# Self attention's start and the place of the mask: a smaller first transfer, an early table load, a bank for the first queries, the bias after the mask

## The chip, the cores and the metric

One core of a Trainium2 chip runs the whole kernel. The metric is the device time of one execution in microseconds; lower is better. TensorE (PE) multiplies, VectorE (DVE), ScalarE (ACT) and GpSimd (POOL) do the elementwise work, SyncE (SP) issues most transfers. Each engine has its own queue and takes it in order; between engines semaphores carry the order.

## The reference

A decoder layer on x of 32 sequences with 64 tokens each and 256 features, in float32, with a layer norm (no scale or shift) after each of three parts:

```
x = layernorm(x + self_attention(x))       # 16 heads of 16, causal
x = layernorm(x + cross_attention(x, ctx)) # 32 query heads of 8, 8 key/value heads
x = layernorm(x + experts(x))              # 64 experts, top 6 of a softmax, 176 wide; one shared of 352
```

In self attention the scores of a head, for query s and key t, are (q k^T + slope * (t - s)) / 4, then 30 * tanh(scores / 30), masked where t comes after s, then softmax, times the values, then the output projection with Wo and bo. Queries, keys and values have biases as well. The change touches that first line alone.

## The kernel before

The 2048 tokens are 16 tiles of 128 tokens (two sequences each). Self attention, cross attention and the expert part follow each other. For each engine the work is written out by hand as steps i of a software pipeline: `self_step(i, r)` exists once each for TensorE, VectorE and ScalarE and runs i from -4 (TensorE, ScalarE) or -3 (VectorE) up to 15 or 16. `there(i, s)` says whether tile i + s exists. What stands in one step belongs to several tiles, and the order inside it is the order of the engine's queue.

The projections go by pairs of tiles (256 tokens). `keys_of(p)` (L703) multiplies both chunks of the keys of pair p into PSUM bank 2, `queries_of(p)` (L712) the first chunk of queries into the same bank, so it waits (`qk_ev`) for ScalarE to have emptied the keys. The second chunk of queries and the values (`values_of`, L719) use bank 3. They need x turned (features by tokens), `xT_sb`, which SyncE brings in four transfers of 512 tokens (`columns_in`, L301). SyncE's queue starts with wk, then the first of these, wq, bq, bk, wv and so on. Before its first step ScalarE waits for the small biases (`l_bqk`), `heads`, `vinit` and `dinit`.

For one tile the work goes as follows:
- TensorE `scores_of` (L736, L747) into banks 0 and 1; VectorE L1106 adds the slopes' bias, into `prob`; ScalarE tanh (L555) and exp (L558); VectorE multiplies by the causal mask (L1133);
- TensorE probs times values (L777) into bank 4 or 5, with the sum of each head in one column more; VectorE reciprocal (L1125) and product (L1127) into `ctxn`; TensorE turns it (L806) into bank 6; ScalarE empties that (L563) into `ctxnT`;
- TensorE output projection (L820) into bank 7; VectorE adds x (L1143), takes mean and variance (L1145, L1147), GpSimd takes the root (L105 to L109), VectorE scales (L1137).

In step i the queues hold, in this order:
- VectorE: L1106 for tile i+1; in even steps L1113 (second chunk of queries of a pair); in step -1 the output bias (L1118: `bo_sb` plus the product of bv and Wo, which TensorE has put into bank 4, L813) and its addition to the first rows of x (L1087, `with_bias`); L1125 and L1127 for tile i; L1133 for tile i+1; L1137 for tile i-1; L1143, L1145 and L1147 for tile i; in steps 1, 5 and 9 another `with_bias`.
- ScalarE: tanh and exp for tile i+1, L563 for tile i, then keys (L521, even steps) or queries (L529, four instructions, odd steps), and values (L538).
- TensorE: probs times values of tile i, keys or queries (L699), the turning (L806), in odd steps the second chunk of queries (L699), the values (L730), the output projection, and the scores of tile i+2.

`masked`, `exped`, `ctx_n`, `ctx_t` and `relc` are semaphores of these hand-overs. `relc` counts the output bias (1) and the `with_bias` additions; TensorE waits for `relc` 1 ahead of its first probs times values, since bank 4 held the bias product.

Of the kernel before, what the change touches and what calls it, by code (L numbers as in the profile page):

```python
# [18 lines left out]
ALU = mybir.AluOpType  # L19
ACT = mybir.ActivationFunctionType  # L20
# [5 lines left out]
P = 128  # L26
D = 256
KC = D // P
B, S = 32, 64
T = B * S  # L30
NT = T // P
H, HD = 16, 16
# [29 lines left out]
def wait(eng, sem, value):  # L62

    if isinstance(value, int) and value <= 0:
        return
    eng.wait_ge(sem, value)
# [45 lines left out]
def decoder(nc, x, xT, ctxT, ctx, wqT, wkT, wvT, woT, bq, bk, bv, bo, slopes, gwT, wgu, wdn, wsgu, wsda, wsdb, out):  # L112
    with ExitStack() as stack:
        def sb(name, shape, dt=F32):
            return stack.enter_context(nc.sbuf_tensor(name, shape, dt))

        def sem(name):
            return stack.enter_context(nc.semaphore(name))
# [6 lines left out]
        ps = stack.enter_context(nc.psum_tensor("ps", [P, 8, N512], F32))  # L125
# [5 lines left out]
        xT_sb = sb("xT_sb", [P, KC, T])  # L131
        share = xT_sb[:, :, :].rearrange("p c t -> p (c t)").rearrange("p (i d) -> p i d", i=NT)
        reg_qk = sb("reg_qk", [P, 2 * KC * T])
        PAIR = 2 * P
# [9 lines left out]
        qdiag = reg_q[:, 0:NQ].rearrange("p (r c h t) -> p r c h t", r=2, c=KC, h=QH)  # L144
# [16 lines left out]
        prob = sb("prob", [P, 2, H * S])  # L161
# [8 lines left out]
        wq_sb, wk_sb, wv_sb, wo_sb = (sb(n, [P, KC, D]) for n in ("wq_sb", "wk_sb", "wv_sb", "wo_sb"))  # L170
        bq_sb, bk_sb = sb("bq_sb", [P, KC]), sb("bk_sb", [P, KC])
        bv_sb, bo_sb = sb("bv_sb", [P, 2]), sb("bo_sb", [P, D])
        head, head2, bqh = sb("head", [P, QH]), sb("head2", [P, 2 * QH]), sb("bqh", [P, KC, QH])
        sl_sb = sb("sl_sb", [P, H])
        gw_sb = sb("gw_sb", [P, KC, NE])
# [9 lines left out]
        ident, ones, tri = sb("ident", [P, P]), sb("ones", [P, P]), sb("tri", [P, P])  # L185
        rel_i, rel, mask = sb("rel_i", [P, S], I32), sb("rel", [P, S]), sb("mask", [P, S])
# [38 lines left out]
        outr = share  # L225


        l_xT = [sem(f"l_xT{n}") for n in range(T // N512)]
        l_x = [sem(f"l_x{n}") for n in range(T // N512)]
        l_sl, l_wq, l_wk, l_bqk, l_wv, l_wo, l_ctx, l_late = (sem(n) for n in ("l_sl", "l_wq", "l_wk", "l_bqk", "l_wv", "l_wo", "l_ctx", "l_late"))  # L230
        const, vinit, xinit, relc, dinit = sem("const"), sem("vinit"), sem("xinit"), sem("relc"), sem("dinit")
# [62 lines left out]
        def there(i, shift=0):  # L294

            return not isinstance(i, int) or 0 <= i + shift < NT
# [3 lines left out]
        def _(sp):  # L300
            def columns_in(n):  # L301
                cols512 = slice(n * N512, (n + 1) * N512)
                sp.dma_start(xT_sb[:, :, cols512], xT[:, :, cols512]).then_inc(l_xT[n], 16)

            sp.dma_start(wk_sb[:], wkT).then_inc(l_wk, 16)
            columns_in(0)
            sp.dma_start(wq_sb[:], wqT).then_inc(l_wq, 16)
            sp.dma_start(bq_sb[:], bq).then_inc(l_bqk, 16)
            sp.dma_start(bk_sb[:], bk).then_inc(l_bqk, 16)
# [204 lines left out]
        def _(sc):  # L514
# [9 lines left out]
            def queries_in(p):  # L524

                sc.wait_ge(qk_mm, 2 * p + 2)
                wait(sc, sc_mm, 2 * (p - 1))
                for h in range(QH):
                    a.activation(qdiag[:, p % 2, 0, h, :], ps[:, 2, 0:PAIR], ACT.Identity,  # L529
                                 bias=bqh[:, 0, h:h + 1], scale=head[:, h:h + 1]).then_inc(qk_ev, 1)  # L530

            def v_in(j):
# [18 lines left out]
            def self_step(i, r):  # L551
# [23 lines left out]
                if there(i, 3):  # L575
                    v_in(i + 3)

            sc.wait_ge(l_bqk, 32)
            sc.wait_ge(heads, 1)
            sc.wait_ge(vinit, 3)  # L580
# [114 lines left out]
        def _(pe):  # L695
            mm = pe.matmul
            def chunk(w, c, p, bank, at_c):
                for k in range(KC):
                    last = mm(ps[:, bank, at_c * PAIR:(at_c + 1) * PAIR], w[:, k, c * P:(c + 1) * P], xT_sb[:, k, p * PAIR:(p + 1) * PAIR],  # L699
                              start=(k == 0), stop=(k == KC - 1))  # L700
                return last

            def keys_of(p):  # L703

                if p % 2 == 0:
                    pe.wait_ge(l_xT[p // 2], 16)
                wait(pe, qk_ev, EV * p)
                for c in range(KC):
                    last = chunk(wk_sb, c, p, 2, c)
                last.then_inc(qk_mm, 1)  # L710

            def queries_of(p):  # L712

                if p == 0:
                    pe.wait_ge(l_wq, 16)
                pe.wait_ge(qk_ev, EV * p + EV_K)
                chunk(wq_sb, 0, p, 2, 0).then_inc(qk_mm, 1)

            def values_of(j):  # L719

# [49 lines left out]
            def self_step(i, r):  # L770
                if there(i):
                    pe.wait_ge(masked, i + 1)
                    pe.wait_ge(v_ev, 2 * i + 2)
                    wait(pe, ctx_n, i - 1)
                    pe.wait_ge(relc, 1)
                    for h in range(H):
                        last = mm(ps[(h % 2) * S:(h % 2 + 1) * S, 4 + r, (h // 2) * 34:(h // 2 + 1) * 34],  # L777
                                  prob[:, r, h * S:(h + 1) * S],
                                  v_sb[:, i % VR, h, :, :],
                                  start=True, stop=True)  # L780
                    last.then_inc(pv_mm, 1)
                if i == NT - 3:
                    pe.wait_ge(x1_done, 2)
                    pe.wait_ge(qk_ev, EV * NT // 2)
                    pe.wait_ge(qk_dve, NT // 2)
                    pe.wait_ge(v_ev, 2 * NT)
                    for j in range(2):
                        for c in range(KC):
                            last = pe.transpose(ps[:, 2 + j, c * P:(c + 1) * P], x_sb[:, j, c * P:(c + 1) * P], ident[:])
                        last.then_inc(x1_t, 1)  # L790
                if i == NT - 2:
                    pe.wait_ge(x1_ev, 2)
                    scores(0, 0, 0)
                if i == NT - 1:
                    scores(0, 0, 1)
                if there(i, 4) and i % 2 == 0:
                    keys_of((i + 4) // 2)
                if there(i, 3) and i % 2:
                    queries_of((i + 3) // 2)
                if i == 0:  # L800
                    pe.wait_ge(const, 3)
                if there(i):
                    pe.wait_ge(ctx_n, i + 1)
                    wait(pe, ctx_ev, i)
                    for b in range(2):
                        last = pe.transpose(ps[:, 6, b * P:(b + 1) * P], ctxn[:, r, b * P:(b + 1) * P], ident[:])  # L806
                    last.then_inc(ctx_t, 1)
                if there(i, 3):
                    values_of(i + 3)
                if i == -1:  # L810
                    pe.wait_ge(l_wo, 48)
                    for q2 in range(2):
                        last = mm(ps[:, 4, 0:D], bv_sb[:, q2:q2 + 1].to_broadcast([P, P]), wo_sb[:, q2, :],  # L813
                                  start=(q2 == 0), stop=(q2 == 1))
                    last.then_inc(bo_mm, 1)
                if there(i):
                    pe.wait_ge(ctx_ev, i + 1)
                    wait(pe, o_res, i)
                    for q2 in range(2):
                        last = mm(ps[:, 7, 0:D], ctxnT[:, r, q2 * P:(q2 + 1) * P], wo_sb[:, q2, :],  # L820
                                  start=(q2 == 0), stop=(q2 == 1))
                    last.then_inc(o_mm, 1)
                if there(i, 2):
                    scores_of(i + 2)
# [225 lines left out]
        def _(ve):  # L1050
# [50 lines left out]
            def self_step(i, r):  # L1101
# [7 lines left out]
                if there(i, 2) and i % 2 == 0:  # L1109
                    p = (i + 2) // 2  # L1110
                    ve.wait_ge(v_ev, 2 * (2 * p + 1))
                    wait(ve, sc_mm, 2 * (p - 1))
                    v.scalar_tensor_tensor(qdiag[:, p % 2, 1, :, :], ps[:, 3, PAIR:2 * PAIR].unsqueeze(1).to_broadcast([P, QH, PAIR]),  # L1113
                                           bq_sb[:, 1:2], head[:].unsqueeze(2).to_broadcast([P, QH, PAIR]),
                                           ALU.add, ALU.mult).then_inc(qk_dve, 1)
                if i == -1:
                    ve.wait_ge(bo_mm, 1)
                    v.tensor_tensor(bo_sb[:], bo_sb[:], ps[:, 4, 0:D], ALU.add).then_inc(relc, 1)  # L1118
                    ve.wait_ge(relc, 1)
                    with_bias(0)  # L1120
                if there(i):
# [4 lines left out]
                    ve.wait_ge(ctx_rec, i + 1)  # L1126
                    v.tensor_tensor(ctxn[:, r, :].rearrange("p (b j e) -> p j b e", b=2, j=8), cp[:, :, :, 0:HD],  # L1127
                                    crec[:, r, :, :].unsqueeze(3).to_broadcast([P, 8, 2, HD]), ALU.mult).then_inc(ctx_n, 1)
                if there(i, 1):
                    j, q = i + 1, 1 - r  # L1130
                    ve.wait_ge(exped, j + 1)
                    pv = prob[:, q, :].rearrange("p (h s) -> p h s", h=H)
                    v.tensor_tensor(pv, pv, mask[:].unsqueeze(1).to_broadcast([P, H, S]), ALU.mult).then_inc(masked, 1)  # L1133
                if there(i, -1):
                    j = i - 1
                    ve.wait_ge(ln_rs, j + 1)
# [309 lines left out]
```

## Time and profile before

| | |
|---|---|
| three runs, us | 746.86, 747.83, 753.88 (median 747.83) |
| the profiled execution, us | 751.07, span 749.3 |
| TensorE busy | 680.0 us, 91% of the span |
| VectorE, GpSimd, ScalarE busy | 505.1, 389.5, 285.9 us |
| mean granted clock of TensorE | 0.969 |

Times in rows are microseconds from the start of the span. An instruction's row gives its start, its duration, engine, line and operands; in brackets stands how long the engine had been idle and what ended that. A row with several instructions (x4) starts with the first and lasts to the end of the last. "PEclk" is the granted clock of TensorE as a share of 2.4 GHz. At the very start of the trace it reads 1.00 where nothing is recorded yet; there the matmuls' own durations tell the clock.

### The profile page before, as it was taken

To read this page: it belongs to the slowest core of one execution; us is meant where nothing else is said; L and a number is where in the kernel's file an instruction comes from. 1 tells how busy PE (TensorE), PEld (TensorE's weight loads), DVE (VectorE), ACT (ScalarE), POOL (GpSimd) and SP (SyncE) were. 2 spreads that over 40 slices of the span, in tenths; PEclk is the share of its full clock that TensorE was granted. 3 is DMA by queue.
4 is the path that set the end of the run, shared out by engine and by line. 5 is a ranking of instruction groups with operands and counts; after the bars stand their busy time and mean duration, and the time that the engine had idled before them with its cause. 6 is when DMAs were issued, how large, how long until landed. Compare 5 with 4: busy or idle time off the path is not lost.

```text
span 749.3 us, 17628 instructions
## 1 busy us (share of the span) xinstructions
PE 680.0 (91%) x4632; PEld 460.9 (62%) x4633; DVE 505.1 (67%) x1647; ACT 285.9 (38%) x597; POOL 389.5 (52%) x510
## 2 busy tenths in 40 slices
PE   4899988798899999887999999999999999999774
PEld 3666655466557567554666666666666666666422
DVE  4678786699887888555666666666666666665516
ACT  2576663355665665620222222222222222222103
POOL 5045432126777776772556665566655555555310
PEclk9999998899999999999999999999999999999878
DMA  8633330125452522233788988989888898987883
GB/s 242 185 122 120 121 120 1 44 79 195 158 201 96 189 96 90 83 121 107 167 200 191 225 203 206 215 202 219 200 212 214 197 213 192 215 191 126 250 239 120
DMA packets 96715, 123.02 MB, mean 164 GB/s; under 512 B 11040, under 2 KB 76800, under 8 KB 96512
## 3 DMA queue, kind: packets, MB, share of 16 engines
q1 hardware_dynamic: 38608, 56.76, 22.5%
q0 software_dynamic: 23616, 30.69, 22.1%
q10 hardware_dynamic: 34416, 34.66, 17.1%
q8 instruction: 37, 0.61, 0.3%
q14 instruction: 38, 0.31, 0.1%
HBM read 71.33 MB, written 50.73 MB: 163 GB/s over the span
## 4 chain that ended last, share of the span: by engine, by line
PE 72%; DVE 11%; issue 6%; DMA 3%; ACT 3%; POOL 3%; DVEq 1%; SPq 0%; POOLq 0%; ACTq 0%
PE ps L985 19%; PE ps L1004 14%; PE ps L995 6%; PE ps L861 4%; PE ps L975 4%; PE ps L850 3%; PE ps L870 3%; PE ps L766 3%; PE ps L699 3%; PE ps L839 2%; PE ps L820 2%; PE ps L1037 2%; PE ps L730 2%; POOL rows_d L478 2%; DMA acc_d<-reg_q,toks 1%
## 5 line engine op out<-in xcount | busy, mean ns | idle before, releaser
L499 POOL DMA_INDIRECT acc_d<-reg_q,toks x132 | 207.4, 1571 | 164.8 <-DVE reg_q L1342 143.9
L985 PE MATMUL ps<-wring,reg_q 128*128 x528 | 179.2, 462 | 1.6 <-DVE reg_q L1312 1.6
L1004 PE MATMUL ps<-wring,reg_q 88*128 x528 | 135.9, 379 | 0.6 <-ACT reg_q L664 0.6
L1004 PEld LDWEIGHTS ps<-wring,reg_q 88*128 88x128 f32 x528 | 99.5, 190 | 36.7 <-issue 4.0
L478 POOL DMA_INDIRECT rows_d<-x_sb,slot x96 | 93.5, 974 | 38.2 <-issue 27.3
L985 PEld LDWEIGHTS ps<-wring,reg_q 128*128 128x128 f32 x528 | 90.6, 192 | 30.1 <-issue 2.4
L664 ACT ACTIVATE reg_q<-ps 88x256 f32<-88x256 f32 x132 | 50.2, 380 | 134.1 <-PE ps L995 113.1
L668 ACT ACTIVATE reg_q<-ps 128x176 f32<-128x176 f32 x132 | 41.9, 318 | 139.1 <-PE ps L985 139.1
L1312 DVE COPY reg_q<-ps 128x256 f32<-128x256 f32 x132 | 56.1, 425 | 49.0 <-PE ps L975 43.7
L1342 DVE TENSOR_SCALAR reg_q<-ps,wcol 128x256 f32<-128x256 f32 x132 | 63.8, 484 | 32.9 <-PE ps L1004 32.3
L1322 DVE TENSOR_TENSOR reg_q<-reg_q,ps 128x176 f32<-128x176 f32 x132 | 44.7, 338 | 47.5 <-ACT reg_q L668 47.1
L995 PE MATMUL ps<-ident,reg_q 128*88 128x128 f32 x264 | 55.6, 292 | 7.5 <-issue 4.3
L105 POOL TENSOR_SCALAR ltmp<-lmv 128x1 f32<-128x1 f32 x32 | 8.8, 274 | 98.6 <-DVE lmv L1147 76.0
L995 PEld LDWEIGHTS ps<-ident,reg_q 128*88 128x88 f32 x264 | 21.7, 122 | 50.4 <-DVE reg_q L1322 45.6
L975 PE MATMUL ps<-ident,reg_q 128*128 128x128 f32 x264 | 50.5, 274 | 0.0
L766 PE MATMUL ps<-reg_qk,x1T 64*64 64x512 f32 x256 | 37.0, 649 | 9.8 <-issue 4.3
L861 PE MATMUL ps<-reg_v,wsgu_sb 128*128 128x512 f32 (+1 forms) x96 | 44.0, 602 | 0.8 <-DVE off L1218 0.8
L850 PEld LDWEIGHTS ps<-xval,prob 128*64 128x64 f32 x1024 | 32.5, 138 | 18.4 <-ACT prob L592 16.7
L549 ACT ACTIVATE reg_v<-reg_v 128x1024 f32<-128x1024 f32 x32 | 33.7, 1054 | 19.4 <-DVE reg_v L1098 19.0
L1098 DVE TENSOR_TENSOR reg_v<-ps,xmax 128x1024 f32<-128x1024 f32 x32 | 39.2, 1224 | 1.1
L1096 DVE TENSOR_REDUCE xmax<-ps 128x16 f32<-128x1024 f32 x32 | 39.1, 1222 | 0.1
L850 PE MATMUL ps<-xval,prob 128*64 128x18 f32 x1024 | 35.7, 213 | 3.2 <-ACT prob L592 3.1
(204 smaller groups left out, 1046.6 us busy)
## 6 DMA issues: line engine op xcount, KB each, us to landing
wring<-in_wgu SPq DMA_DIRECT2D x64, 352.0 KB
reg_q<-rows_d ACTq DMA_DIRECT2D x134, 136.0 KB, 3.1
wring<-in_wdn SPq DMA_DIRECT2D x64, 176.0 KB
rows_d<-pad ACTq DMA_DIRECT2D x4, 2176.0 KB, 8.9
acc_d<-pad ACTq DMA_DIRECT2D x4, 1664.0 KB, 8.5
reg_qk<-in_ctxT SPq DMA_DIRECT2D x256, 8.0 KB
reg_qk<-acc_d SPq DMA_DIRECT2D x8, 512.0 KB, 8.3
acc_d<-reg_q,toks POOLq DMA_INDIRECT x132, 4.7
```

The lines of the kernel that those rows point to most:

```text
L478: g.indirect_dma_start(out=rows_d[:, :], out_offset=bass.IndirectOffsetOnAxis(ap=slot[:, 8 * j + k:8 * j + k + 1], axis=0), in_=x_sb[:, j, ...
L499: g.indirect_dma_start(out=acc_d[:, :], out_offset=bass.IndirectOffsetOnAxis(ap=toks[:, q:q + 1], axis=0), in_=y_sb[:, q, :], in_offset=No ...
L664: a.activation(actT[0:FH, r, :], ps[0:FH, 4 + r, 0:2 * P], ACT.Copy).then_inc(b_actT, 1)
L766: last = mm(ps[t, (2 * c if i else 2) + g, :], x1T[half, r, c, t], xkeys[r][half, c, :, t], start=True, stop=True)
L850: last = mm(ps[b * S:(b + 1) * S, 6, (8 * c + n) * 18:(8 * c + n + 1) * 18], xpT[:, c, n * P + b * S:n * P + (b + 1) * S], xval[:, 2 * i + ...
L861: last = mm(ps[0:m, bank + u, :], wsgu_sb[:, k, u * SF + f0:u * SF + f0 + m], x2T[:, k, n * N512:(n + 1) * N512], start=(k == 0), stop=(k ...
L975: last = pe.transpose(ps[:, r, c * P:(c + 1) * P], xg[:, q, c * P:(c + 1) * P], ident[:])
L985: last = mm(ps[:, 2 + r, 0:2 * F], xgT[:, r, c * P:(c + 1) * P], wring[:, bass.ds(w_slot * W_SLOT + c * 2 * F, 2 * F)], start=(c == 0), st ...
L995: last = pe.transpose(ps[0:FH, 4 + r, c * P:(c + 1) * P], act[:, r, c * FH:(c + 1) * FH], ident[:])
L1004: last = mm(ps[:, 6 + r, 0:D], actT[0:FH, r, c * P:(c + 1) * P], wring[0:FH, bass.ds(slots[0] * W_SLOT + WGU + c * D, D)], start=(c == 0), ...
L1312: v.tensor_copy(xgT[:, r, :], ps[:, r, 0:D]).then_inc(b_xgT, 1)
L1342: v.tensor_scalar(y_sb[:, q, :], ps[:, 6 + r, 0:D], wcol[:, r:r + 1], None, ALU.mult).then_inc(b_y, 1)
```

## The change

SyncE brings the first 512 tokens of turned x in two transfers of 256, with semaphores of their own (`l_pair`), and `keys_of` waits for its own half. ScalarE runs one small `Identity` on a constant ahead of its first waits. The first chunk of queries of pair 0 goes into bank 5 and doesn't wait for the keys to be emptied. The product for the output bias goes into bank 7, and the wait for `relc` 1 stands ahead of the first output projection. In VectorE's `self_step` the mask's block stands ahead of the output bias of step -1 and of the normalising of tile i.

```diff
--- before.py
+++ after.py
@@ -170,6 +170,7 @@
         wq_sb, wk_sb, wv_sb, wo_sb = (sb(n, [P, KC, D]) for n in ("wq_sb", "wk_sb", "wv_sb", "wo_sb"))
         bq_sb, bk_sb = sb("bq_sb", [P, KC]), sb("bk_sb", [P, KC])
         bv_sb, bo_sb = sb("bv_sb", [P, 2]), sb("bo_sb", [P, D])
+        first = sb("first", [P, 1])
         head, head2, bqh = sb("head", [P, QH]), sb("head2", [P, 2 * QH]), sb("bqh", [P, KC, QH])
         sl_sb = sb("sl_sb", [P, H])
         gw_sb = sb("gw_sb", [P, KC, NE])
@@ -225,6 +226,7 @@
         outr = share
 
 
+        l_pair = [sem(f"l_pair{p}") for p in range(2)]
         l_xT = [sem(f"l_xT{n}") for n in range(T // N512)]
         l_x = [sem(f"l_x{n}") for n in range(T // N512)]
         l_sl, l_wq, l_wk, l_bqk, l_wv, l_wo, l_ctx, l_late = (sem(n) for n in ("l_sl", "l_wq", "l_wk", "l_bqk", "l_wv", "l_wo", "l_ctx", "l_late"))
@@ -303,7 +305,9 @@
                 sp.dma_start(xT_sb[:, :, cols512], xT[:, :, cols512]).then_inc(l_xT[n], 16)
 
             sp.dma_start(wk_sb[:], wkT).then_inc(l_wk, 16)
-            columns_in(0)
+            for p in range(2):
+                pair = slice(p * PAIR, (p + 1) * PAIR)
+                sp.dma_start(xT_sb[:, :, pair], xT[:, :, pair]).then_inc(l_pair[p], 16)
             sp.dma_start(wq_sb[:], wqT).then_inc(l_wq, 16)
             sp.dma_start(bq_sb[:], bq).then_inc(l_bqk, 16)
             sp.dma_start(bk_sb[:], bk).then_inc(l_bqk, 16)
@@ -526,7 +530,7 @@
                 sc.wait_ge(qk_mm, 2 * p + 2)
                 wait(sc, sc_mm, 2 * (p - 1))
                 for h in range(QH):
-                    a.activation(qdiag[:, p % 2, 0, h, :], ps[:, 2, 0:PAIR], ACT.Identity,
+                    a.activation(qdiag[:, p % 2, 0, h, :], ps[:, 2 if p else 5, 0:PAIR], ACT.Identity,
                                  bias=bqh[:, 0, h:h + 1], scale=head[:, h:h + 1]).then_inc(qk_ev, 1)
 
             def v_in(j):
@@ -575,6 +579,8 @@
                 if there(i, 3):
                     v_in(i + 3)
 
+            sc.wait_ge(const, 1)
+            a.activation(first[:], ones[:, 0:1], ACT.Identity)
             sc.wait_ge(l_bqk, 32)
             sc.wait_ge(heads, 1)
             sc.wait_ge(vinit, 3)
@@ -702,7 +708,9 @@
 
             def keys_of(p):
 
-                if p % 2 == 0:
+                if p < 2:
+                    pe.wait_ge(l_pair[p], 16)
+                elif p % 2 == 0:
                     pe.wait_ge(l_xT[p // 2], 16)
                 wait(pe, qk_ev, EV * p)
                 for c in range(KC):
@@ -713,8 +721,9 @@
 
                 if p == 0:
                     pe.wait_ge(l_wq, 16)
-                pe.wait_ge(qk_ev, EV * p + EV_K)
-                chunk(wq_sb, 0, p, 2, 0).then_inc(qk_mm, 1)
+                if p:
+                    pe.wait_ge(qk_ev, EV * p + EV_K)
+                chunk(wq_sb, 0, p, 2 if p else 5, 0).then_inc(qk_mm, 1)
 
             def values_of(j):
 
@@ -772,7 +781,6 @@
                     pe.wait_ge(masked, i + 1)
                     pe.wait_ge(v_ev, 2 * i + 2)
                     wait(pe, ctx_n, i - 1)
-                    pe.wait_ge(relc, 1)
                     for h in range(H):
                         last = mm(ps[(h % 2) * S:(h % 2 + 1) * S, 4 + r, (h // 2) * 34:(h // 2 + 1) * 34],
                                   prob[:, r, h * S:(h + 1) * S],
@@ -810,12 +818,14 @@
                 if i == -1:
                     pe.wait_ge(l_wo, 48)
                     for q2 in range(2):
-                        last = mm(ps[:, 4, 0:D], bv_sb[:, q2:q2 + 1].to_broadcast([P, P]), wo_sb[:, q2, :],
+                        last = mm(ps[:, 7, 0:D], bv_sb[:, q2:q2 + 1].to_broadcast([P, P]), wo_sb[:, q2, :],
                                   start=(q2 == 0), stop=(q2 == 1))
                     last.then_inc(bo_mm, 1)
                 if there(i):
                     pe.wait_ge(ctx_ev, i + 1)
                     wait(pe, o_res, i)
+                    if i == 0:
+                        pe.wait_ge(relc, 1)
                     for q2 in range(2):
                         last = mm(ps[:, 7, 0:D], ctxnT[:, r, q2 * P:(q2 + 1) * P], wo_sb[:, q2, :],
                                   start=(q2 == 0), stop=(q2 == 1))
@@ -1113,9 +1123,14 @@
                     v.scalar_tensor_tensor(qdiag[:, p % 2, 1, :, :], ps[:, 3, PAIR:2 * PAIR].unsqueeze(1).to_broadcast([P, QH, PAIR]),
                                            bq_sb[:, 1:2], head[:].unsqueeze(2).to_broadcast([P, QH, PAIR]),
                                            ALU.add, ALU.mult).then_inc(qk_dve, 1)
+                if there(i, 1):
+                    j, q = i + 1, 1 - r
+                    ve.wait_ge(exped, j + 1)
+                    pv = prob[:, q, :].rearrange("p (h s) -> p h s", h=H)
+                    v.tensor_tensor(pv, pv, mask[:].unsqueeze(1).to_broadcast([P, H, S]), ALU.mult).then_inc(masked, 1)
                 if i == -1:
                     ve.wait_ge(bo_mm, 1)
-                    v.tensor_tensor(bo_sb[:], bo_sb[:], ps[:, 4, 0:D], ALU.add).then_inc(relc, 1)
+                    v.tensor_tensor(bo_sb[:], bo_sb[:], ps[:, 7, 0:D], ALU.add).then_inc(relc, 1)
                     ve.wait_ge(relc, 1)
                     with_bias(0)
                 if there(i):
@@ -1126,11 +1141,6 @@
                     ve.wait_ge(ctx_rec, i + 1)
                     v.tensor_tensor(ctxn[:, r, :].rearrange("p (b j e) -> p j b e", b=2, j=8), cp[:, :, :, 0:HD],
                                     crec[:, r, :, :].unsqueeze(3).to_broadcast([P, 8, 2, HD]), ALU.mult).then_inc(ctx_n, 1)
-                if there(i, 1):
-                    j, q = i + 1, 1 - r
-                    ve.wait_ge(exped, j + 1)
-                    pv = prob[:, q, :].rearrange("p (h s) -> p h s", h=H)
-                    v.tensor_tensor(pv, pv, mask[:].unsqueeze(1).to_broadcast([P, H, S]), ALU.mult).then_inc(masked, 1)
                 if there(i, -1):
                     j = i - 1
                     ve.wait_ge(ln_rs, j + 1)
```

## Rows read from the trace of the kernel before

**Rows 1.** The page's chain that ended last, as shares of the span by engine.
```profile
PE 72%; DVE 11%; issue 6%; DMA 3%; ACT 3%; POOL 3%; DVEq 1%; SPq 0%; POOLq 0%; ACTq 0%
```

**Rows 2.** Chain of waits, 0 to 31 us: start us, us, what.
```profile
0.81 0.40 SPq L305
...
1.26 5.98 DMA xT_sb<-in_xT
...
7.38 3.77 PE ps L699 x8
...
11.23 1.28 ACT L521
...
13.51 3.75 PE ps L699 x8
...
27.17 0.43 DVE bo_sb L1118
...
27.62 1.23 DVE x_sb L1087
```

**Rows 3.** Timeline, 96 to 110 us: start us, us, engine, line, operation [idle before].
```profile
96.90 1.22 DVE L1106 TENSOR_TENSOR prob<-ps,bias 128x1024 f32<-128x1024 f32 x1
...
99.22 0.25 DVE L1125 RECIPROCAL crec<-ps 128x16 f32<-128x16 f32 x1
99.24 1.06 ACT L558 ACTIVATE prob<-prob 128x1024 f32<-128x1024 f32 x1
...
99.99 0.44 PE L806 MATMUL ps<-ident,cbuf 128*128 128x128 f32 x2 [1.31 <-DVE cbuf L1127]
...
100.33 1.22 DVE L1133 TENSOR_TENSOR prob<-prob,mask 128x1024 f32<-128x1024 f32 x1 [0.40 <-ACT prob L558]
...
101.13 1.03 PE L820 MATMUL ps<-wo_sb,cbuf 128*128 128x256 f32 x4
...
102.09 1.09 PE L747 MATMUL ps<-reg_q,reg_qk 64*64 64x256 f32 x16
...
103.27 1.20 DVE L1106 TENSOR_TENSOR prob<-ps,bias 128x1024 f32<-128x1024 f32 x1
...
105.16 0.44 PE L806 MATMUL ps<-ident,cbuf 128*128 128x128 f32 x2
...
106.68 0.38 ACT L563 ACTIVATE cbuf<-ps 128x256 f32<-128x256 f32 x1
106.69 1.23 DVE L1133 TENSOR_TENSOR prob<-prob,mask 128x1024 f32<-128x1024 f32 x1 [1.59 <-ACT prob L558]
...
107.16 1.09 PE L820 MATMUL ps<-wo_sb,cbuf 128*128 128x256 f32 x4
107.83 0.41 DVE L1137 TENSOR_SCALAR x_sb<-res,lmv,lrs 128x256 f32<-128x256 f32 x1
...
109.36 1.20 DVE L1106 TENSOR_TENSOR prob<-ps,bias 128x1024 f32<-128x1024 f32 x1
```

**Rows 4.** Window: stretch, its length, PE busy (x), PEclk, DMA share, GB/s.
```profile
31.00:110.00 79.00, 73.95 (x794) 1.00 0.36 116
```

**Rows 5.** Line 1106: ns min/median/max, first and last start in us.
```profile
L1106 DVE TENSOR_TENSOR prob<-ps,bias x16: 1203/1205/1225, 23.5 to 124.0; 128x1024 f32<-128x1024 f32 x16
```

**Rows 6.** DMA issues, first 30 us: KB each, median us to landing.
```profile
wk_sb<-in_wkT SPq DMA_DIRECT2D x1, 256.0 KB, 2.8
```

**Rows 7.** Timeline, 110 to 116 us, then windows of all engines, clock after POOL.
```profile
112.43 0.69 PE L806 MATMUL ps<-ident,cbuf 128*128 128x128 f32 x2 [2.11 <-DVE cbuf L1127]
...
115.90 0.45 PE L747 MATMUL ps<-reg_q,reg_qk 64*64 64x256 f32 x4
...
112.00:115.00 3.00, 2.57 (x7) 2.17 (x8) 1.93 (x3) 1.26 (x3) 0.33 (x2) 0.50 0.00 0
...
122.00:125.50 3.50, 3.50 (x49) 2.41 (x48) 2.31 (x5) 0.26 (x1) 1.60 (x6) 0.51 0.00 0
...
132.50:139.00 6.50, 6.00 (x22) 2.07 (x22) 2.13 (x7) 1.33 (x2) 0.53 (x3) 0.50 0.05 13
```

## The prediction

> **What bounds the kernel now.** I read the chain of waits first. Most of the span is TensorE [rows 1], so something moved off TensorE earns nothing, and something that makes TensorE wait costs its full length. All four edits act in the first stage, self attention; so I read that stage alone.
>
> Its beginning is in the chain of waits of the first 31 us [rows 2]. TensorE's first matmul waits for the turned x, which is 5.98 us on its way. The keys take 3.77 us for eight matmuls. Then ScalarE loads its table (1.28 us) and empties bank 2, and only at 13.51 does TensorE start on the queries. Later VectorE adds the output bias (27.17), adds it to the rows (27.62) and only then masks tile 0, for which TensorE's first probs times values waits.
>
> The rest of the stage is sixteen tiles, one after the other. The timeline of two of them [rows 3] shows how they turn. VectorE's L1106 adds the bias to the scores of tile i+1, ScalarE does tanh and exp on it, VectorE normalises the context of tile i (L1125, L1127) **while ScalarE is at that**, and TensorE turns it (L806). VectorE masks tile i+1 (L1133) last, beside the output projection (L820). From one L1106 to the next it is 6.37 us (96.90 to 103.27) and then 6.09 (to 109.36). TensorE is busy 73.95 of 79 us there [rows 4]. There are sixteen such L1106, from 23.5 to 124.0 us [rows 5].
>
> **The change part by part.**
>
> *First transfer of turned x in two.* The keys of pair 0 now wait for 256 KB, not 512. A transfer of 256 KB that stood alone at the head of the queue took 2.8 us to land [rows 6], the present one 5.98 [rows 2]. So the gain lies between nothing (the halves share the same 16 engines, in pieces half as long) and 5.98 - 2.8 = 3.2 us. I take the middle, 1.6. SyncE issues one DMA more, ahead of wq, bq and bk. The wk issue takes 0.40 us [rows 2], so wq and bk land about half a microsecond later: wq isn't needed before the keys are done, and bk only when ScalarE empties them. If that cover were gone it would cost that half microsecond once. The second half lands long before the keys of pair 1 are computed. The Trainium skill ("DMA: Bandwidth & Descriptors", Anatomy of one DMA) gives each DMA a fixed cost of about 2.0 us whatever its size; as an estimate by that page, half the bytes would take 2.0 + 3.98/2 = 3.99 us, a gain of 2.0 and a sum that is 0.4 us lower. Nothing below uses that figure.
>
> *Table loaded early, and first queries in bank 5.* These go together. With a bank of their own the first queries no longer wait for ScalarE; TensorE goes from the keys (end 7.38 + 3.77 = 11.15) straight to what it starts at 13.51 now: 2.36 us saved. The 1.28 us of the table lie inside these 2.36, and after the bank change ScalarE has the time of queries, second query chunk and values (over 5 us of matmuls) to catch up, so the early load is worth nothing more. VectorE's constants are ready by then too.
>
> *Output bias behind the first mask.* The mask of tile 0 no longer stands behind L1118 (0.43) and L1087 (1.23), so probs times values of tile 0 could start up to 1.66 us earlier [rows 2]. But VectorE has the same things to do before the context of tile 0 is normalised, only in another order, and TensorE turns that context right after. I take nothing.
>
> So the beginning is worth 1.6 + 2.36, about -4.0 us, between -2.4 and -5.6 (and up to 1.7 more if the mask's early start stays).
>
> *What the same edit does to every other tile.* The diff doesn't move the first mask alone. It moves the whole `if there(i, 1)` block of the mask ahead of the normalising of tile i, **in every step**. VectorE runs in order. The mask of tile i+1 waits for exp of tile i+1, and queued behind that wait now stand L1125 and L1127 of tile i; for L1127 waits TensorE's turning (L806), and behind it in TensorE's queue the values, the output projection and the scores of tile i+2, which the next L1106 needs. What was parallel becomes a ring through four engines. Its length from the rows [rows 3]:
> - L1106 to the mask: at 96.90 and (exp 99.24 + 1.06) 100.33, that is 3.43 us; 103.27 to 106.69, 3.42;
> - the mask, to the next on VectorE: 106.69 to 107.83, 1.14 us;
> - reciprocal and product, to the turning: 99.22 to 99.99, 0.77;
> - turning to output projection: 99.99 to 101.13, 1.14 us in an even step; 105.16 to 107.16, 2.00 in an odd one, which has a chunk of queries more;
> - output projection to the next L1106: 101.13 to 103.27, 2.14; 107.16 to 109.36, 2.20.
>
> Sums: 3.43 + 1.14 + 0.77 + 1.14 + 2.14 = 8.62 instead of 6.37, and 3.42 + 1.14 + 0.77 + 2.00 + 2.20 = 9.53 instead of 6.09. That is 5.69 us per two tiles. Between the first steady L1106 and the last lie 14 tiles: 7 x 5.69 = **+39.8 us**. No cover is left: what hid the exp was the normalising itself, and the transfers of the stage wait for the tiles, not the reverse.
>
> *The clock.* In the new ring TensorE has about 4.03 us of work from an even output projection to the next turning (101.13 to 105.16), and the turning comes 2.14 + 3.42 + 1.14 + 0.77 = 7.47 us after it: idle for 3.4 us. In the other step it has one us more and idles 2.5. Now look at what happened where it stood idle 2.11 us before the turning at 112.43: the granted clock was 0.50 afterwards, 1.2 instead of 2.4 GHz [rows 7]. It was 0.51 and 0.50 in two later stretches, each behind another pause. In the steady stage, with pauses up to 1.31 us [rows 3], it stayed at 1.00 [rows 4]. So I expect TensorE to fall to 1.2 GHz about once in each tile. The price of one fall: turning to scores took 3.47 us at the low clock (112.43 to 115.90) against 2.10 (99.99 to 102.09), so 1.37. In odd steps the chunk of four matmuls costs 3.77/2 - 0.86 = 1.0 more. Mean 1.87, times 14: **+26.2 us**. Bounds: nothing, and every matmul of the ring at half speed, 3.1 us in an even step (1.14 + 0.96 + 1.02) and 4.0 in an odd one: 50 us.
>
> **Sum:** 39.8 + 26.2 - 4.0 = +62.0. The profiled execution took 751.07 (span 749.3), which gives 813; it was 3.2 us above the median of the three runs, 747.83, so against the median I predict **810**.
>
> **The rivals.**
> 1. *The ring is longer, the clock doesn't fall.* For it: one long stretch at 1.00 although TensorE paused at nearly every other tile [rows 4]; which pauses the clock forgives can't be read beyond 1.31 us. Against it: all three slow stretches of this stage [rows 7]. 747.8 + 39.8 - 4.0 = 784. Chance 0.18.
> 2. *The other side: the mask's new place is free.* ScalarE already takes the turned context (L563) only after exp of the next tile [rows 3]: turned from 99.99 on, while exp ended at 99.24 + 1.06 = 100.30; and what was turned at 105.16 was emptied at 106.68, some 1.2 us after it was ready. So the normalising has slack, and if mask, normalising, turning fitted into it, only the gain of the beginning would be left, 744. But exp end to output projection is 0.83 us at 100.30, and needs 1.14 + 0.77 + 1.14 = 3.05 in the new order. It decides where exp ends more than 2.2 us earlier than it does; nothing in the diff makes ScalarE earlier. Chance 0.04.
> 3. *TensorE falls and stays down for the whole stage*, so that the upper bound is paid: 747.8 + 39.8 + 50 - 4 = 834. Against it: each low stretch was followed by a full one once matmuls ran without a pause. Chance 0.06.
>
> The forecast itself gets 0.72, with a range of its own from 793 (a fall in every second tile, 13 us, and a bigger gain at the start) to 824 (a cold price of 40).
>
> **How the numbers follow.** About 1% is what a measurement of this kernel can tell from no change. The range takes in the forecast and most of rival 1: 781 to 824. Faster by over 1%: rival 2 gives 744, within 1%, so only its fringe, 0.02; same 0.03; slower 0.95.
>
> **What would show it.** In the profile of after: L1125 stands right behind L1133, VectorE waits for exp some 2.2 us ahead of each mask, and L1106 follow each other at 8.6 to 9.5 us at the full clock, more at the low one. L806 has a VectorE wait of 2.5 to 3.4 us in every tile. The granted clock of the stage is clearly under 1 (rival 1: at 1.00). The last L1106 comes near 124 + 60. The first queries follow the keys with no gap, the table load stands near 2 us, and the first key matmul is near 5.8. After 200 us nothing differs but the shift. I am wrong if the L1106 keep a distance near 6.4, or if a later stage gives the time back.

## The result, and the profile after

The changed kernel takes 813.77 us (six runs, 811.94 to 817.7) where the kernel before takes 750.29 in its own six; the ratio is 1.0859, with a 95% interval from 1.0815 to 1.0903. I had said 810, from 781 to 824. The profiled executions have spans of 811.1 and 749.3 us, 61.8 apart.

Line numbers have moved: the score addition L1106 is L1116, the mask L1133 is L1130, reciprocal and product L1125 and L1127 are L1140 and L1142, the turning L806 is L814, values L730 are L739, the output projection L820 is L830, scores L747 are L756, ScalarE's L555, L558 and L563 are L559, L562 and L567.

The beginning, in the timeline of after (start us, us, engine, line, operation, and in brackets the idle time before it):

```profile
0.81 1.28 ACT L583 ACT_TABLE_LOAD   x1 [0.67 <-PEq L1446]
...
4.48 3.75 PE L705 MATMUL ps<-xT_sb,wk_sb 128*128 128x256 f32 x8 [4.48 <-DMA xT_sb<-in_xT]
...
7.06 3.26 DVE L1078 CAST rel<-rel_i 128x64 f32<-128x64 int32 x1
...
8.02 2.63 PE L705 MATMUL ps<-xT_sb,wq_sb 128*128 128x256 f32 x8
...
11.91 1.97 PE L705 MATMUL ps<-xT_sb,wk_sb 128*128 128x256 f32 x8 [0.39 <-ACT reg_q L533]
...
14.31 1.28 DVE L1123 SCALAR_TENSOR_TENSOR reg_q<-ps,bq_sb,head 128x1024 f32<-128x1024 f32 x1
...
15.74 1.10 PE L739 MATMUL ps<-wv_sb,xT_sb 128*128 128x256 f32 x4 [1.87 <-DVE reg_q L1123]
...
17.94 1.22 DVE L1116 TENSOR_TENSOR prob<-ps,bias 128x1024 f32<-128x1024 f32 x1 [2.34 <-PE ps L756]
```

Against [rows 2] the keys start 2.90 us earlier in this profile, and the queries follow them without a pause. The first score addition is at 17.94, where it was at 23.5 [rows 5]. What TensorE waits for now is VectorE's L1123 (1.87 us ahead of 15.74).

Two tiles, in the same view:

```profile
105.43 1.23 DVE L1116 TENSOR_TENSOR prob<-ps,bias 128x1024 f32<-128x1024 f32 x1 [0.66 <-PE ps L756]
...
107.77 1.06 ACT L562 ACTIVATE prob<-prob 128x1024 f32<-128x1024 f32 x1
108.86 1.23 DVE L1130 TENSOR_TENSOR prob<-prob,mask 128x1024 f32<-128x1024 f32 x1 [2.21 <-ACT prob L562]
110.00 0.25 DVE L1140 RECIPROCAL crec<-ps 128x16 f32<-128x16 f32 x1
...
110.77 0.44 PE L814 MATMUL ps<-ident,cbuf 128*128 128x128 f32 x2 [3.30 <-DVE cbuf L1142]
...
111.91 1.90 PE L739 MATMUL ps<-wv_sb,xT_sb 128*128 128x256 f32 x4
...
113.60 1.88 PE L830 MATMUL ps<-wo_sb,cbuf 128*128 128x256 f32 x4
...
116.60 1.21 DVE L1116 TENSOR_TENSOR prob<-ps,bias 128x1024 f32<-128x1024 f32 x1
...
122.75 0.69 PE L814 MATMUL ps<-ident,cbuf 128*128 128x128 f32 x2 [3.26 <-DVE cbuf L1142]
...
127.39 1.21 DVE L1116 TENSOR_TENSOR prob<-ps,bias 128x1024 f32<-128x1024 f32 x1
```

Here is the ring. VectorE stands idle 2.21 us until exp of tile i+1 is there, then masks, and only then normalises tile i; TensorE has been idle 3.30 us by then. The values (111.91) take 1.90 us for what took 1.03 in [rows 3]: TensorE is at its lower level. From one score addition to the next it is 11.17 us in an odd step and 10.79 in an even one; in [rows 3] an odd step took 6.09 and an even one 6.37.

The sixteen score additions of after (as [rows 5]), and windows of it (stretch, its length, busy time of PE, PEld, DVE, ACT and POOL, then the granted clock):

```profile
L1116 DVE TENSOR_TENSOR prob<-ps,bias x16: 1205/1222/1226, 17.9 to 181.4; 128x1024 f32<-128x1024 f32 x16
```

```profile
24.00:181.40 157.40, 107.05 (x880) 74.69 (x880) 74.94 (x123) 60.80 (x106) 36.32 (x111) 0.81 0.24 75
174.80:198.60 23.80, 17.39 (x114) 9.28 (x114) 10.59 (x20) 4.76 (x8) 4.41 (x16) 0.54 0.01 3
```

And the waits of 31 to 181 us (engine, line, waited for: us in total, times, longest):

```profile
PE ps L814 <- DVE cbuf L1142: 46.1, 13, 4.4
```

Thirteen times TensorE waits for the normalised context, 3.5 us on average; in [rows 3] such a wait was 1.31 us, and at every other tile only. TensorE is busy 107 of 157 us of the stage where it was busy 74 of 79 [rows 4], and its mean granted clock there is 0.81 where it was 1.00. At the end of the stage follows a low stretch of over 20 us.

The difference of the spans is then this. From the addition of tile 1 to that of tile 15 it is 157.3 us (24.1 to 181.4) instead of 94.1 (29.9 to 124.0): +63.2. Tile 1 comes at 24.1 instead of 29.9: -5.8. From tile 15 to the end of the span it is 629.7 instead of 625.3: +4.4.

### The profile page after: what moved, and what is told of

It is laid out like the page before. It is cut to its first block, busy times and chain, and to the rows that moved or that the text cites. A ratio compares the mean times of both kernels' runs of the same rounds, so it can differ in the third digit from the quotient of the medians.

```text
span 811.1 us, 17617 instructions
## 1 busy us (share of the span) xinstructions
PE 701.6 (87%) x4632; PEld 473.4 (58%) x4633; DVE 506.2 (62%) x1647; ACT 287.4 (35%) x598; POOL 387.7 (48%) x510
## 4 chain that ended last, share of the span: by engine, by line
PE 66%; DVE 12%; issue 9%; ACT 6%; DMA 3%; POOL 2%; DVEq 1%; SPq 0%; POOLq 0%; ACTq 0%
PE ps L995 18%; PE ps L1014 13%; PE ps L1005 5%; PE ps L871 4%; PE ps L985 3%; PE ps L860 3%; PE ps L880 3%; PE ps L775 3%; PE ps L830 2%; DVE prob L1116 2%; ACT prob L559 2%; ACT prob L562 2%; PE ps L739 2%; PE ps L849 2%; PE ps L756 2%
## 5 line engine op out<-in xcount | busy, mean ns | idle before, releaser
L995 PE MATMUL ps<-wring,reg_q 128*128 x528 | 181.6, 467 | 1.9 <-DVE reg_q L1322 1.9
L814 PE MATMUL ps<-ident,cbuf 128*128 128x128 f32 x32 | 8.7, 364 | 51.5 <-DVE cbuf L1142 51.5
L1153 DVE TENSOR_TENSOR res<-ps,x_sb 128x256 f32<-128x256 f32 x16 | 6.8, 424 | 62.3 <-issue 54.3
```

The lines of the kernel that those rows point to most:

```text
L995: last = mm(ps[:, 2 + r, 0:2 * F], xgT[:, r, c * P:(c + 1) * P], wring[:, bass.ds(w_slot * W_SLOT + c * 2 * F, 2 * F)], start=(c == 0), st ...
```

## The experiments

In all, theory A is that of the forecast: the mask's place makes a ring through four engines, and the pauses it leaves bring TensorE to 1.2 GHz. "The first-mask version" is the changed kernel with the mask ahead in step -1 alone.

**e1_mask_first_alone.** On the kernel before:

```diff
+                if there(i, 1):            # the mask's block, ahead of L1125
...
-                if there(i, 1):            # its old place, behind L1127
```

> The kernel before with nothing changed but the mask's block, which stands ahead of the normalising in every step (behind the output bias in step -1). Theory A (the mask's place makes a ring and the pauses bring TensorE to 1.2 GHz): the whole loss without the gain of the start, +64 to +70 us against the kernel before, L1106 of tiles 1 to 15 some 63 us further apart than the 94.1 us of before. Rival B (part of the loss comes from the start's edits, for instance the output bias between bank 7 and the first mask): under +55. Rival C (the mask's place is free): within 3 us of before.

Measured: 1.0943 of before (1.088 to 1.1005), +70.7 us. Tile 1 to tile 15: 155.5 us (+61.4). So this one edit alone makes the whole loss of the stage. The profiled execution is 75.3 us longer than the one of before, and what it has above theory A's figure lies behind the stage: from tile 15 to the end it is 640.9 us here (824.6 - 183.7), against 625.3 before. That stretch isn't the mask's doing alone: in e9 below, which has the mask in its old place, it was 637.5.

**e2_first_mask_only.** On the changed kernel:

```diff
-                if there(i, 1):            # ahead of the output bias
+                if there(i, 1) and i == -1:
...
+                if there(i, 1) and not (i == -1):   # ahead of L1137, as before
```

> The changed kernel, but the mask stands ahead only in step -1, in all later steps behind the normalising as before. Theory A: the gain of the start is left, first to last tile as before (94 us), 4 to 7 us faster than before, about 0.993. Rival B: still slower than before. Rival D (the start's gain is given back later in the stage): within 1.5 us of before, with the last score addition near 124 us as before.

Measured: 0.9911 of before (0.9876 to 0.9946). It was run a second time, beside another version:

> The version with the mask ahead only in step -1, a second time, beside the one with the constants moved: again about 0.99 of before, and 1 to 2 us above the other if the constants were the bound.

Measured the second time: 0.9979 (0.9951 to 1.0007). The version beside it is e8, with 0.9977; the medians are 746.45 and 748.95 us, but by the ratios the two are the same. Whether the constants were the bound can't be told from these two times. The profile of the first:

```profile
L1116 DVE TENSOR_TENSOR prob<-ps,bias x16: 1203/1206/1226, 17.9 to 116.1; 128x1024 f32<-128x1024 f32 x16
```

All of the loss is gone and the gain of the start is left: tile 15 at 116.1, 7.9 us earlier than before. Of these, 5.8 are the start's. The other 2.1 are clock: before fell to 0.50 and 0.51 in its last two tiles [rows 7], which took 7.73 and 6.89 us, where here they took 6.35 and 6.09. In the second run one of them took 7.97 again, and tile 15 came at 117.6. Rivals B and D fall. In the time of the kernel this shows less surely than in the trace: 0.9% faster in one run and 0.2% in the other, whose interval takes in no change.

**e4_half_the_steps.** On the changed kernel, as e2 with `(i < 0 or i % 2)` for the condition.

> The changed kernel, with the mask ahead in step -1 and in the odd steps alone (1 to 15), behind the normalising in even ones. Theory A: odd steps as in the changed kernel, 9.5 us at the full clock, even ones as before, 6.4; so about half of the loss: 7 x 3.4 = 24 us for the ring, something between 5 and 13 for the clock, less 6 at the start: +23 to +31 us against before. Rival F (one late tile delays all that follow and the loss isn't a sum over steps): nearly the whole loss, over +50, or nearly none, under +10.

Measured: 1.0409 (1.0351 to 1.0468), +30.6 us, at the upper end of theory A's range. Tile 1 to tile 15: 129.4 us, so seven odd steps cost 35.3 of the 63.2 that fourteen cost. The loss is a sum over steps, and F falls; the odd steps carry a little more than half, as the ring's lengths said (3.44 against 2.25 us). Less the ring's 24, that leaves 11.3 us for the clock, inside the 5 to 13 expected. The profiled execution is 34.6 us longer than before's because 5.1 more came behind tile 15.

**e3_filler_matmuls.** On the changed kernel, in TensorE's step ahead of the turning:

```diff
+                if there(i) and i < NT - 1:
+                    for n in range(7 if i % 2 else 5):
+                        mm(ps[:, 6, D:2 * D], ident[:], wo_sb[:, 0, :], start=True, stop=True)
```

> The changed kernel with work added: ahead of each turning of tiles 0 to 14 TensorE does 5 (even tiles) or 7 (odd) matmuls of 128x256 whose product nobody reads, in the pause in which it waits. Theory A, with the clock as a cause of its own: the granted clock stays at 1.00 from tile 1 to tile 14, each tile takes the ring's 8.6 or 9.5 us, and the kernel is about 23 us faster than the changed one although it does more: near +37 us against before. Rival E (the low clock costs nothing, the ring alone is over 60 us): no faster than the changed kernel. If the filler doesn't hold the clock up: the same or slower than the changed kernel.

Measured: 1.0512 (1.045 to 1.0574), +38.4 us, though TensorE does more than in the changed kernel. Its score additions, the windows (columns as above) and two turnings in its timeline:

```profile
L1119 DVE TENSOR_TENSOR prob<-ps,bias x16: 1204/1212/1226, 17.9 to 158.9; 128x1024 f32<-128x1024 f32 x16
```

```profile
24.00:159.00 135.00, 121.16 (x1053) 92.86 (x1053) 74.64 (x123) 59.41 (x106) 35.65 (x108) 0.97 0.29 88
```

```profile
73.09 3.19 PE L812 MATMUL ps<-wo_sb,ident 128*128 128x256 f32 x14
76.55 0.44 PE L817 MATMUL ps<-ident,cbuf 128*128 128x128 f32 x2 [0.28 <-DVE cbuf L1145]
...
83.42 2.32 PE L812 MATMUL ps<-wo_sb,ident 128*128 128x256 f32 x10
87.72 0.44 PE L817 MATMUL ps<-ident,cbuf 128*128 128x128 f32 x2 [1.98 <-DVE cbuf L1145]
```

This parts the two causes. With the pauses filled the clock is 0.97 instead of 0.81, and tile 1 to tile 15 takes 134.8 us: +40.7 over before. The other 22.5 us (157.3 - 134.8) are clock. Where TensorE went through a step without a low stretch, the ring has nearly the length of the forecast, 8.62 us in an even step and 9.47 in an odd one (forecast 8.62 and 9.53):

```profile
122.11 1.22 DVE L1119 TENSOR_TENSOR prob<-ps,bias 128x1024 f32<-128x1024 f32 x1
...
130.73 1.21 DVE L1119 TENSOR_TENSOR prob<-ps,bias 128x1024 f32<-128x1024 f32 x1
...
140.20 1.21 DVE L1119 TENSOR_TENSOR prob<-ps,bias 128x1024 f32<-128x1024 f32 x1
```

The clock isn't 1.00 because the filler was short in two places: behind pauses of 1.98 us (ahead of 87.72) and 2.01 us (ahead of 145.53) the output projection ran slow again, 1.91 and 1.75 us instead of 1.03. These two steps took 10.81 and 10.20 us, 1.6 each more than their links at the full clock add up to (9.18 and 8.61). So 22.5 us is rather a lower bound, and an estimate of the clock's whole cost is 22.5 + 3.2 = 25.7.

**What the start's edits are worth.** Four kernels, each the first-mask version with one of these edits undone, timed once each. From so few times the totals can't be weighed; the place of the first score addition is what they were made for.

> The version with the mask ahead only in step -1, without the small Identity on ScalarE, so that the table is loaded when the keys are to be emptied. Prediction's view (the early load is worth nothing once the queries have their own bank): first score addition within 0.3 us of the 17.9 us of that version. Rival (the queries' emptying is late next, and the keys of pair 1 wait for it): 0.5 to 1.3 us later, since TensorE already waits 0.39 us for ScalarE there at 11.9.

> The version with the mask ahead only in step -1, with one transfer of 512 tokens as before. If the split is worth what the first key matmul shows (7.38 before, 4.48 after): first key matmul at 7.2 to 7.6, and the first score addition 1 to 3 us later than 17.9. If VectorE's constants, which end at 14.3 in both kernels, are the bound: the first score addition under 1 us later.

> The version with the mask ahead only in step -1, with the first queries in bank 2 again behind ScalarE's emptying. TensorE waits about 1.1 us (the two emptyings, 0.84, and the hand-overs) ahead of the queries; VectorE's constants end at 14.3 all the same, so the first score addition is 0 to 1.5 us later than 17.9 if the clock rises as early, 2 to 4 later if the pause keeps TensorE at 1.2 GHz for longer.

> The changed kernel with the mask behind the normalising in every step, step -1 too; the output bias still in bank 7. Prediction's view (the first mask's earlier place is worth nothing): score addition of tile 1 at 24.1 to 24.4 and of tile 15 within 1 us of the 116.1 of the version with the mask ahead in step -1. Rival: up to 1.7 us later.

Measured, in us from the start of the span:

| | first key matmul | L1123 | first score addition | tile 1's | span |
|---|---|---|---|---|---|
| before | 7.38 | 19.92 | 23.55 | 29.90 | 749.3 |
| first-mask version | 4.63 | 14.32 | 17.95 | 24.11 | 739.2 |
| without the early table load | 4.48 | 14.31 | 17.94 | 24.11 | 742.1 |
| with one transfer | 5.74 | 14.31 | 17.94 | 24.11 | 741.6 |
| queries in bank 2 | 4.84 | 15.57 | 19.20 | 25.36 | 747.1 |
| no mask ahead, step -1 neither | 4.58 | 14.32 | 17.94 | 24.30 | 755.1 |

The early table load is worth nothing, as forecast (its rival falls: TensorE waits 1.25 us for ScalarE instead of 0.26 ahead of the keys of pair 1, and these end at 14.40, before L1123 is done, all the same). The split was worth nothing in this run either: one transfer landed at 5.74, and the 1.1 us vanish in the wait for L1123. But landing varies: one transfer landed at 5.74, 6.80 and 7.38 (e6, e1, before), the first half between 4.48 and 5.97 (eleven runs, median 4.87). No run shows the first-mask version with one transfer that lands at 7.38; that is 2.75 us later than 4.63, and the wait for L1123 is 1.87 us long, so what the split is worth then is open. The queries' own bank is worth 1.3 us as things stand. The first mask's earlier place is worth 0.2 at tile 1; at tile 15 e9 comes at 117.57, more than the 1 us expected behind 116.06, but the second run of the first-mask version had it at 117.59. What stands behind all of them is VectorE, whose constants end at 14.3.

The values of the edits taken one at a time (0, 0 and 1.3) don't add up to the 5.6 us by which the first score addition moved, since each covers for the others. With the queries in bank 2 the addition was still 4.35 us earlier than before: the keys started 2.54 earlier, and the pause between keys and queries was 1.10 instead of 2.38, without the table load of 1.28. So the early load is worth nothing only beside the queries' own bank.

**The constants.** First both groups of them moved, on the first-mask version:

> The version with the mask ahead only in step -1, and VectorE's constants moved: rel and mask ahead of the wait for the small biases, the seven for the routing behind step -2. If VectorE's constants hold the second chunk of queries (L1123 at 14.3, for which TensorE waits 1.9 us): first score addition 1.3 to 2 us earlier than 17.9, and the kernel 7 to 9 us faster than before. If something else is right behind: under 0.5 us earlier.

Measured: 0.9977 (0.9947 to 1.0007), and the first score addition at 19.05, later, not earlier. Neither line of the expectation came true. The timeline shows why:

```profile
4.23 6.09 DVE L1073 CAST rel<-rel_i 128x64 f32<-128x64 int32 x1
...
6.34 3.93 POOL L443 MEMSET xval<- 128x4608 f32 x1
```

A cast of 64 columns took 6.09 us; it began 2.8 us earlier than in the changed kernel and ended at the same 10.32, when GpSimd's clearing was over (an earlier memset of GpSimd was under way when it began), and now the small bias that ScalarE waits for stood behind it. Then the routing's seven constants alone, and the same with GpSimd's clearing held back:

```diff
+                if i == -2:                # behind self_step(-2): ei, eo, off, bi, b_row, eop, logit
...
+            pool.wait_ge(c_dve, 7)         # e12 only, ahead of the memset of xval
```

> The version with the mask ahead only in step -1, and only the seven constants for the routing moved behind step -2. VectorE is then free for L1123 at about 12.9 instead of 14.3, the values' emptying is done by 12.5: first score addition 1.2 to 1.5 us earlier than 17.9, and some 0.998 of that version's time.

> The same, and GpSimd's clearing of xval (6.33 to 10.26 us) waits until VectorE has done the seven constants that the attention needs. In the runs so far the cast of rel ended at 10.32 whether it began at 4.23, 7.06 or 8.69. If VectorE's cast is held up by GpSimd's clearing, it now takes under 0.5 us and L1123 starts with the values' emptying, near 12.5 or before; first score addition 15.5 to 16.6. If the cast is slow by itself: it takes 1.6 to 3.3 us as before.

Measured: e11 0.9946 (0.991 to 0.9982), first score addition at 17.13; e12 0.9947 (0.9903 to 0.9991), at 17.30. From the timeline of e12:

```profile
7.80 0.19 DVE L1079 CAST rel<-rel_i 128x64 f32<-128x64 int32 x1
...
11.25 3.94 POOL L444 MEMSET xval<- 128x4608 f32 x1 [4.86 <-DVE bias L1083]
12.33 1.28 DVE L1116 SCALAR_TENSOR_TENSOR reg_q<-ps,bq_sb,head 128x1024 f32<-128x1024 f32 x1 [1.13 <-ACT reg_qk L543]
13.53 1.72 DVE L1164 CAST ei<-ei_i 128x64 f32<-128x64 int32 x1
```

The cast takes 0.19 us when GpSimd isn't clearing: it was held up, and that is shown. Not every instruction is: L1116 took its usual 1.28 us beside the same clearing (12.33). But the moved constants then fell beside the moved clearing (1.72 us for a cast of 0.2), and the first score addition waited for them: the second part of that expectation failed. e11's gain in the trace was 0.8 us where I expected 1.2 to 1.5, as its keys began 1.3 us later (5.97) and L1115 then waited 0.61 us for ScalarE. e11, e12 and the first run of e2 (0.9946, 0.9947, 0.9911) have intervals that lie wholly below 1; between them these runs can't decide.

## Why the prediction was right, point by point

- **The ring.** Forecast +39.8 us from fourteen tiles, at the full clock; with the pauses filled it was +40.7, and single steps at the full clock took 8.62 and 9.47 us. The links are those named: VectorE waits 2.21 us for exp (forecast 2.2), and from the mask to the turning it is 1.91 us (108.86 to 110.77), as 1.14 + 0.77 said. That the diff moves the mask in every step, while its description speaks of the first, was the reading on which everything hung; e1 and e2 show it from both sides.
- **The clock.** Forecast +26.2 us; the filler gives 22.5 and the estimate above 25.7. That TensorE would fall because of the pauses, and rival 1 (0.18) would not come, was right: 0.81, against 0.97 with filler. But the two prices inside were wrong in opposite ways. I gave 1.37 us to an even step and 2.37 to an odd one. From the turning to the scores it was 1.6 more than with filler in both, on average (3.67 instead of 2.10, and 4.59 instead of 2.96). The 1.0 us for the odd step's chunk of queries wasn't paid, because TensorE was still at the full clock for it: it took 1.06 us, not 1.9 (the rows below), and the low stretch came behind it. And some 4 us in all (an estimate: 25.7 less the 21.7 that the fourteen turnings to scores add up to) came behind the scores, where I had counted nothing. That the sum came near is luck in part.

```profile
110.77 0.44 PE L814 MATMUL ps<-ident,cbuf 128*128 128x128 f32 x2 [3.30 <-DVE cbuf L1142]
...
111.04 1.06 PE L705 MATMUL ps<-xT_sb,wq_sb 128*128 128x256 f32 x4
...
115.42 1.09 PE L756 MATMUL ps<-reg_q,reg_qk 64*64 64x256 f32 x16
```

- **The stage as a whole.** Forecast 39.8 + 26.2 = +66.0, measured +63.2. The step missed is that the kernel before paid for low stretches itself: its last two tiles [rows 7] held 2.2 us of them, which I saw and used for the price, but didn't take off. Against the first-mask version, whose clock was 1.00 throughout (92.0 us from tile 1 to tile 15), the stage is 65.3 longer.
- **The beginning.** Forecast -4.0, measured -5.8 at tile 1, beyond the -5.6 of my bounds, though inside the 1.7 more that I allowed if the mask's early start stayed. That isn't where it came from: the mask's place gave 0.2, and the first score addition was already 5.6 earlier. The step that failed is the account of the terms:
  - I gave 1.6 us to the transfer. The first key matmul stood at 4.48 (I had said near 5.8), and by the medians of all runs it moved by 1.9; but in e6 nothing of 1.1 us reached the first score addition. The prediction's estimate by the Trainium skill (a gain of 2.0 us) comes near that 1.9, but the section that it names ("DMA: Bandwidth & Descriptors", Anatomy of one DMA) describes transfers that GpSimd issues, and SyncE issues these.
  - I gave 2.36 us to the bank; undoing it alone costs 1.3. The early table load (at 0.81, where I had said near 2) and the first mask's place were forecast at nothing and are 0.0 and 0.2.
  - I left out that TensorE reaches 2.4 GHz earlier (the values at 10.49 took 1.03 us, at 17.06 in the kernel before 1.91). That the missing pause did that isn't shown: in e1, with the old pause of 2.38, the values at 16.27 took 1.03 us as well.
  - VectorE's constants, which I called ready, become the bound (TensorE waits 1.87 us for L1123).
- **The end.** I said that after 200 us nothing differs but the shift. From tile 15 on it was +4.4 us, and 3.6 of them had come by the tenth instruction of ScalarE behind it (25.8 us after that addition instead of 22.2), in the stretch of over 20 us at the lower level from 174.8 on. The same kind of stretch came at the change to cross attention in e7, from 114.3 to 134.6 at 0.55, and not in e2, which was at 0.92 in that place; so it isn't the mask's doing, or not its alone. Over all kernels here, whose code behind the stage is the same, this part took 621.7 to 640.9 us. What decides whether such a stretch comes is open.
- Rival 2 (the mask's place is free) falls with e1, rival 3 (TensorE stays down) with the clock of 0.81.

The sum, 62.0 us, met the 61.8 of the spans partly by luck: -2.8 in the stage, -1.8 at the start and +4.4 at the end cancelled.

## What to carry to other kernels

In a pipeline that is written out by hand, a block's place in an in-order queue is part of the dependences: look for what stands behind the wait that moves, in every step of the loop, and add up the ring from one profile. Where the ring leaves the matmul engine idle, price the clock on top of it; a filler whose product nobody reads tells the two apart. A price taken from a pause that the kernel has already is paid in the kernel before as well: take it off there. Before making a start shorter, look for the second chain that ends near the same time, here the constants of another engine.

## What the runs showed of the hardware

- A pause of TensorE of 3.5 us in each tile (I had said 2.5 to 3.4) cost at least 22.5 us over 157 in clock alone. In the filler version single pauses of 1.98 and 2.01 us were followed by a low stretch, and one of 1.90 us (ahead of 49.15) was not.
- VectorE's cast of 128x64 took 0.19 us alone and 1.63, 2.35, 3.26 and 6.09 us beside a memset of GpSimd, and ended each time when that memset did. Here an earlier start of it gained nothing and held up what was behind it.
- The place where TensorE falls to its lower level is different in each version. In e9 a long low stretch lies some 60 us behind the stage:

```profile
150.00:175.00 25.00, 21.75 (x240) 15.04 (x238) 22.44 (x66) 12.50 (x22) 12.61 (x30) 0.80 0.38 123
175.00:200.00 25.00, 25.00 (x193) 17.57 (x192) 15.98 (x47) 9.87 (x19) 14.11 (x23) 0.50 0.41 135
```

TensorE was busy all of the second stretch, at 0.50. In e1, too, there is one some 50 us behind the stage (0.52 from 233.7 to 258.7). e9's tile 15 was at 117.6, 1.5 us behind the first-mask version's, and its span 15.9 us longer, so most of that came behind the stage. Single runs of this kernel can't weigh edits of under 1%.
